# Maxima and sums over key partitions: block transposes and quadrant copies on VectorE in place of TensorE transposes

## The chip, the cores and the metric

The kernel runs on the eight cores of one Trainium2 chip, with no traffic between them. The metric is the device time of the slowest core in microseconds. A core has TensorE (matrix products, results in PSUM), VectorE, ScalarE, GpSimd (elementwise work) and SyncE (it only issues transfers). SBUF and PSUM have 128 partitions; a quadrant is 32 of them.

## The reference

An attention layer over 2048 nodes with eight heads, the adjacency added twice to the scores and zeros of it masked, then a residual and a layer norm:

```python
q = (x @ Wq).reshape(h, n, d)
k = (x @ Wk).reshape(h, n, d)
v = (x @ Wv).reshape(h, n, d)
a = jnp.einsum('hnd,hmd->hnm', q, k) * scale
a = a + spatial_encoding + edge_encoding
mask = spatial_encoding == 0.0
a = jnp.where(mask, -1000000.0, a)
a = jax.nn.softmax(a, axis=-1)
a = jnp.where(mask, 0.0, a)
out = jnp.einsum('hnm,hmd->hnd', a, v)
out = out.transpose(1, 0, 2).reshape(n, h * d)
return out @ Wout
```

Both encodings are `adj` here, and the result is `_layernorm(x + out)`. The shapes are n = 2048, d = 256, h = 8. The reshape to `(h, n, d)` is a plain one, without a transpose: head h owns 256 rows of x, and its 2048 queries and keys are those rows times eight column blocks of the weights.

## The kernel before

Each core computes 256 of the 2048 queries of every head. Heads go in four pairs (p = 0 to 3). A pair has four steps, and a step covers two of the eight key blocks. A step s of the scores makes, per pair, a group product (`g`, query times key weights), then scores (`s`) for two 128-key tiles and two heads. A scores tile is 128x512: keys in partitions, and in the free dimension 256 queries for each of two key blocks. Four steps give 16 tiles that stay in SBUF in `scores`. A step t of the values, one pair behind, takes them through `cut` (subtract the maximum), `exp`, `hi` and `lo` (a high part and a residual, since each product is made of three fp32r matmuls over high and residual parts), a transfer product `t` of probabilities with x, and the weighing `o` with the value weights into `ot_acc`. At a pair's end `ot` splits the weighted sum and `out` multiplies by `wout`.

The softmax runs over keys, which lie in partitions. VectorE keeps elementwise running maxima over the 16 tiles in `running_max` (128x1024), and GpSimd running sums of the exponentials in `running_sum`. At the end of a pair a `fold` (L872) takes the larger of the two key blocks, 128x512 left. What remains is a maximum, and later a sum, over the 128 partitions:

- `top`: TensorE transposes four 128x128 squares into a bank of the ring (`queries_first`, L777, with the identity `ident`), so that queries lie in partitions. VectorE reduces over the free dimension (L884), takes the larger of that and a floor for masked keys (L887), and copies each result over 128 columns (L888).
- `shift`: TensorE transposes those four squares back into `shift_row` in PSUM, which then holds each query's maximum in every partition. `cut` (L898) subtracts it.
- `sums`: TensorE transposes the four squares of `running_sum`, and VectorE reduces them (L908). `denom` (L913, L915, L916) adds the masked keys' part and inverts.

One list, `ITEMS`, made by `schedule`, holds the order of all work. Each engine walks it and issues what is its own, so an engine's instructions stand in the order of the list and wait in order behind one another. Products of kinds q, g, s, t, top, sums and out go through five PSUM banks (`ring`) in turn: a product waits until VectorE has read (`bank_free`) what was written there five products earlier. For `q`, `g` and `t` ScalarE copies the high part (L548) and then VectorE makes the residual and frees the bank (L837). A transfer product also waits for the residuals of its probabilities (L903 on VectorE in the first step and the last pair, L488 on GpSimd else). The weighing of a step waits for the residuals of its transfers, and the output product for those of `ot` (L920). `settled` makes VectorE wait for the instruction that it has just issued.

## Time and profile before

| | |
|---|---|
| median of 3 runs | 415.94 us (415.94 to 416.06) |
| profiled execution, span from first to last instruction, slowest core | 393.9 us |
| what lies around the span (415.94 - 393.9) | 22.0 us |
| spans of the eight cores | 392.4 to 393.9 us |
| TensorE busy | 98%, 1778 instructions |
| VectorE busy | 69% |
| ScalarE, GpSimd busy | 45%, 50% |

The profile is of one execution and records no time for it beside the span, so the 22.0 us is the difference to the median of the runs. The span is what the engines' rows describe. Busy shares are means over the whole span, and a single stretch can differ from them.

### The profile page before, as it was taken

To read this page: it belongs to the slowest core of one execution; us is meant where nothing else is said; L and a number is where in the kernel's file an instruction comes from. 1 tells how busy PE (TensorE), PEld (TensorE's weight loads), DVE (VectorE), ACT (ScalarE), POOL (GpSimd) and SP (SyncE) were. 2 spreads that over 40 slices of the span, in tenths; PEclk is the share of its full clock that TensorE was granted. 3 is DMA by queue.
4 is the path that set the end of the run, shared out by engine and by line. 5 is a ranking of instruction groups with operands and counts; after the bars stand their busy time and mean duration, and the time that the engine had idled before them with its cause. 6 is when DMAs were issued, how large, how long until landed. Compare 5 with 4: busy or idle time off the path is not lost.

```text
span 393.9 us, 4823 instructions; the slowest of 8 cores (392.4 to 393.9 us)
## 1 busy us (share of the span) xinstructions
PE 386.0 (98%) x1778; PEld 317.9 (81%) x1778; DVE 271.1 (69%) x397; ACT 178.2 (45%) x324; POOL 196.3 (50%) x133
## 2 busy tenths in 40 slices
PE   8999999999999999999999999999999999999993
PEld 6788878888888888888888888888888888878883
DVE  0888798956666587864857467786575659986555
ACT  1832317827162525734435243771615241775532
POOL 0494423693759521882654820678190942034340
PEclk9999999999999999999999999999999999999999
DMA  7833002210200120100000011020000001000000
GB/s 209 296 82 80 2 0 81 55 53 2 51 30 18 37 78 29 28 27 2 0 0 2 0 48 61 27 54 1 1 2 0 0 2 53 2 0 0 2 0 27
DMA packets 7782, 14.19 MB, mean 36 GB/s; under 512 B 848, under 2 KB 1360, under 8 KB 7760
## 3 DMA queue, kind: packets, MB, share of 16 engines
q1 hardware_dynamic: 7760, 13.90, 12.4%
q8 instruction: 14, 0.23, 0.3%
q14 instruction: 8, 0.07, 0.1%
HBM read 13.63 MB, written 0.26 MB: 35 GB/s over the span
## 4 chain that ended last, share of the span: by engine, by line
PE 94%; DVE 4%; ACT 1%; issue 0%; DVEq 0%; ACTq 0%
PE ring L601 23%; PE ring L602 22%; PE ring L603 22%; PE ot_acc L601 7%; PE ot_acc L602 7%; PE ot_acc L603 7%; PE ring L782 1%; PE ring L777 1%; PE ring L609 1%; DVE running_max L866 1%; DVE y L939 1%; DVE scores L859 1%; DVE pt L903 0%; DVE tt L837 0%; DVE scores L898 0%; PE shift_row L777 0%
## 5 line engine op out<-in xcount | busy, mean ns | idle before, releaser
L488 POOL TENSOR_TENSOR pt<-scores,pt 128x512 fp32r<-128x512 f32 x44 | 70.4, 1631 | 55.7 <-ACT pt L561 55.7
L837 DVE SCALAR_TENSOR_TENSOR tt<-ring,tt 128x512 fp32r<-128x512 f32 x72 | 49.5, 689 | 35.0 <-ACT tt L548 34.9
L837 DVE SCALAR_TENSOR_TENSOR gt<-ring,gt 128x512 fp32r<-128x512 f32 x56 | 38.3, 690 | 49.1 <-ACT gt L548 48.9
L548 ACT ACTIVATE gt<-ring 128x512 fp32r<-128x512 f32 x56 | 33.2, 596 | 84.5 <-PE ring L603 82.7
L548 ACT ACTIVATE tt<-ring 128x512 fp32r<-128x512 f32 x72 | 42.9, 599 | 60.3 <-PE ring L603 60.2
L476 POOL TENSOR_TENSOR running_sum<-running_sum,scores 128x1024 f32<-128x1024 f32 x23 | 55.2, 2399 | 11.9 <-DVE pt L903 10.9
L859 DVE TENSOR_TENSOR scores<-ring,bias 128x512 f32<-128x512 f32 x64 | 43.3, 690 | 14.1 <-PE ring L603 12.2
L601 PE MATMUL ot_acc<-tt,wv_split 128*128 128x512 f32 x128 | 50.4, 394 | 0.2 <-DVE tt L837 0.2
L601 PE MATMUL ring<-pt,xr 128*128 128x512 f32 x128 | 49.9, 390 | 0.0
L603 PE MATMUL ot_acc<-tt,wv_split 128*128 128x512 f32 x128 | 49.9, 390 | 0.0
L602 PE MATMUL ring<-pt,xr 128*128 128x512 f32 x128 | 49.8, 389 | 0.0
L603 PE MATMUL ring<-pt,xr 128*128 128x512 f32 x128 | 49.8, 389 | 0.0
L602 PE MATMUL ot_acc<-tt,wv_split 128*128 128x512 f32 x128 | 49.8, 389 | 0.0
L601 PE MATMUL ring<-qt,wk_split 128*128 128x512 f32 x124 | 48.7, 393 | 0.0
L603 PE MATMUL ring<-qt,wk_split 128*128 128x512 f32 x124 | 48.3, 390 | 0.0
L602 PE MATMUL ring<-qt,wk_split 128*128 128x512 f32 x124 | 48.3, 389 | 0.0
L601 PE MATMUL ring<-gt,xt 128*128 128x512 f32 x112 | 43.9, 392 | 0.0
L603 PE MATMUL ring<-gt,xt 128*128 128x512 f32 x112 | 43.6, 389 | 0.0
L602 PE MATMUL ring<-gt,xt 128*128 128x512 f32 x112 | 43.6, 389 | 0.0
L553 ACT ACTIVATE scores<-scores 128x512 f32<-128x512 f32 x64 | 37.5, 625 | 11.3 <-DVE scores L898 11.1
L898 DVE TENSOR_TENSOR scores<-scores,shift_row 128x512 f32<-128x512 f32 x64 | 41.1, 680 | 1.9 <-PE shift_row L777 1.6
L866 DVE TENSOR_TENSOR running_max<-running_max,scores 128x1024 f32<-128x1024 f32 x24 | 40.2, 1674 | 0.8
(130 smaller groups left out, 624.5 us busy)
## 6 DMA issues: line engine op xcount, KB each, us to landing
raw<-operands SPq DMA_DIRECT2D x28, 256.0 KB, 2.6
scores<-operands SPq DMA_DIRECT2D x12, 256.0 KB, 6.9
bias<-adj SPq DMA_DIRECT2D x8, 256.0 KB, 8.9
scores<-first SPq DMA_DIRECT2D x2, 384.0 KB, 4.6
y<-x_res SPq DMA_DIRECT2D x1, 256.0 KB, 3.0
out<-y SPq DMA_DIRECT2D x2, 128.0 KB, 2.1
```

The costliest lines, as they stand in the source:

```text
L476: nc.gpsimd.tensor_tensor(running_sum[:, :, :, :], slots_of(s, 0) if first else running_sum[:, :, :, :], slots_of(s, kt), ALU.add).then_in ...
L488: nc.gpsimd.tensor_tensor(pt[:, c, 1, :], scores[:, chunk_slot(s, c), :], pt[:, c, 0, :].bitcast(F32), ALU.subtract).then_inc(pt_ready["po ...
L548: nc.scalar.activation(dst[0], src, ACT.Copy, scale=factor).then_inc(hi_ready, 1)
L553: nc.scalar.activation(scores[:, k, :], scores[:, k, :], ACT.Exp, scale=2.0).then_inc(exp_ready, 1)
L601: nc.tensor.matmul(dst, lhs(1), rhs(0), start=first, stop=False)
L602: nc.tensor.matmul(dst, lhs(0), rhs(1), start=False, stop=False)
L603: return nc.tensor.matmul(dst, lhs(0), rhs(0), start=False, stop=last)
L609: return nc.tensor.matmul(two(bank_of(("q", 0, m))), rows_of(LOAD_NO["wq", 0])[:, kc, m * P:(m + 1) * P], x_both, start=kc == 0, stop=kc = ...
L837: nc.vector.scalar_tensor_tensor(out=dst[1], in0=src, scalar=factor, in1=dst[0].bitcast(F32), op0=ALU.mult, op1=ALU.subtract).then_inc(ban ...
L859: nc.vector.tensor_tensor(scores[:, n, :], bank_of(x), bias[:, k, :], ALU.add).then_inc(bank_free, 1)
L866: settled(nc.vector.tensor_tensor(running_max[:, hs, :, :], slots_of(s, 0)[:, hs] if first else running_max[:, hs, :, :], slots_of(s, kt)[ ...
L898: nc.vector.tensor_tensor(two(scores[:, k, :]), two(scores[:, k, :]), row, ALU.subtract).then_inc(shifted, 1)
```

## The change

The transposes on TensorE go, with the identity and the ring banks of `top` and `sums`. VectorE transposes 32x32 blocks instead. On the folded 128x512 tile (`turn`) this puts query c*32+q in partition q of each quadrant and that quadrant's 32 keys side by side in block c, for 16 blocks. A reduction over 32 columns (`peaks`) leaves 128x16: for each quadrant of keys, 32 partitions by 16 blocks of queries. `top` copies quadrants 1 to 3 beside quadrant 0, reduces over the four and the floor, copies the 32x16 result back to the other quadrants, and transposes it, each value repeated over 32 columns, into `shift_row`. The sums go the same way through `sumturn`, `sums` and `denom`, which at the end copies the inverses from 32x16 to the 128x4 that the output wants. ScalarE writes the counts of masked keys in the 32x16 form too, in four operations in place of one. The subtraction now waits for VectorE's own transpose (`top_ready`).

The diff, cut to its core:

```diff
@@ prologue, pair 0
-    items += scores_of(3) + [("fold", 0, BOTH)] + splits(("wv", 0))
-    items += [("q", 1, 0), ("q", 1, 1), ("top", 0, BOTH), g[4][0], ("shift", 0, BOTH)] + splits(("wv", 1))
+    items += scores_of(3) + [("fold", 0)] + splits(("wv", 0))
+    items += [("q", 1, 0), ("turn", 0), ("q", 1, 1), g[4][0], ("peaks", 0), ("top", 0)] + splits(("wv", 1))
@@ schedule, pairs 1 to 3
+            second = transfers(t, 1) if u else []
+            items += tail + second[:1] + ([("sumturn", p - 1)] if tail else []) + second[1:]
+            items += [("sums", p - 1)] if tail else []
...
-            items += splits(("xr", 2 * p)) + scores_of(s) + [("fold", p, BOTH)]
-            items += transfers(t, 1) + tail + splits(("xr", 2 * p + 1))
+            items += splits(("xr", 2 * p)) + scores_of(s) + [("fold", p), ("turn", p), ("peaks", p)]
+            items += tail + transfers(t, 1) + splits(("xr", 2 * p + 1))
...
-            items += [("fold", p, BOTH)] + splits(("xt", 2 * p + 2), ("xt", 2 * p + 3))
-            items += o[:3] + [("ot", p - 1, 0), ("top", p, BOTH), o[3], ("ot", p - 1, 1)]
+            items += [("fold", p), ("turn", p), ("peaks", p)] + splits(("xt", 2 * p + 2), ("xt", 2 * p + 3))
+            items += o[:3] + [("ot", p - 1, 0), ("top", p), o[3], ("ot", p - 1, 1)]
...
-            items += [("top", p, BOTH), ("denom", p - 1)] + o[:2] + [("shift", p, BOTH)] + cuts(t + 1, 0)
+            items += [("top", p), ("sumturn", p - 1), ("sums", p - 1), ("denom", p - 1)] + o[:2] + cuts(t + 1, 0)
@@ TensorE
-                elif x[0] == "top":
-                    pe.wait_ge(max_ready, CHAINS.index(x[1:]) + 1)
-                    queries_first(bank_of(x), running_max, x[2]).then_inc(bank_full, 1)
-                elif x[0] == "sums":
-                    pe.wait_ge(sums_ready, x[1] + 1)
-                    queries_first(bank_of(x), running_sum, BOTH).then_inc(bank_full, 1)
-                elif x[0] == "shift":
-                    pe.wait_ge(top_ready, CHAINS.index(x[1:]) + 1)
-                    queries_first(shift_row[:, x[2][0] * ROWS:(x[2][-1] + 1) * ROWS], running_max, x[2]
-                                  ).then_inc(shift_full, 1)
@@ VectorE
+            def turn(tile):
+
+                return nc.vector.transpose(tile[:, :, 1, :], tile[:, :, 0, :])
+
+            def reduce_squares(dst, tile, op):
+
+                return nc.vector.tensor_reduce(dst.rearrange("p (h c) -> p h c", h=PAIR),
+                                               tile[:, :, 1, :].rearrange("p h (c k) -> p h c k", k=QUAD), AX.X, op)
+
+            def gather_quadrants(tile):
+
+                for n in range(1, QUADS):
+                    last = nc.vector.tensor_copy(tile[0:QUAD, n, :], tile[quadrant(n), 0, :])
+                settled(last)
+
+            def find_top(p):
+                if p == 0:
                     dve.wait_ge(floor_ready, 1)
                 else:
+                    dve.wait_ge(masked_arg_ready, p)
+                gather_quadrants(maxima)
+                settled(nc.vector.tensor_reduce(top[0:QUAD, :], maxima[0:QUAD, :, :].rearrange("p n c -> p c n"), AX.X,
+                                                ALU.max))
+                for n in range(1, QUADS):
+                    last = nc.vector.tensor_copy(top[quadrant(n), :], top[0:QUAD, :])
+                settled(last)
+                nc.vector.transpose(shift_row[:, :].rearrange("p (c q) -> p c q", q=QUAD),
+                                    top[:, :].unsqueeze(2).broadcast_to([P, SQUARES, QUAD])).then_inc(top_ready, 1)
...
             def invert_denominators(p):
+                dve.wait_ge(sums_read, p + 1)
+                gather_quadrants(exp_sums)
                 dve.wait_ge(masked_exp_ready, p + 1)
-                settled(nc.vector.tensor_tensor(masked_part[:, :], masked[:, :], masked_exp[:, :], ALU.mult))
-                dve.wait_ge(bank_free, BANK_NO["sums", p] + 1)
-                settled(nc.vector.tensor_tensor(denom[:, :], masked_part[:, :], exp_sum[:, :], ALU.add))
-                settled(nc.vector.reciprocal(inv_denom[:, :], denom[:, :]))
+                settled(nc.vector.tensor_tensor(exp_sums[0:QUAD, QUADS, :], masked[:, :], masked_exp[:, :], ALU.mult))
+                settled(nc.vector.tensor_reduce(denom[:, :], exp_sums[0:QUAD, :, :].rearrange("p n c -> p c n"), AX.X,
+                                                ALU.add))
+                settled(nc.vector.reciprocal(inv_squares[:, :], denom[:, :]))
+                for n in range(QUADS):
+                    last = nc.vector.tensor_copy(inv_denom[quadrant(n), :],
+                                                 inv_squares.rearrange("p (t n) -> p t n", n=QUADS)[:, :, n])
+                settled(last)
@@ ScalarE
-                counts = ot_acc[:, :, 0].unsqueeze(1).broadcast_to([P, PAIR, TILES])
-                nc.scalar.activation(masked.rearrange("p (h i) -> p h i", h=PAIR), counts, ACT.Copy, scale=1.0 / BIG
-                                     ).then_inc(masked_ready, 1)
+                for n in range(QUADS):
+                    counts = ot_acc[quadrant(n), :, 0].unsqueeze(1).broadcast_to([QUAD, PAIR, TILES])
+                    last = nc.scalar.activation(masked.rearrange("p (h i n) -> p h i n", h=PAIR, i=TILES)[:, :, :, n],
+                                                counts, ACT.Copy, scale=1.0 / BIG)
+                last.then_inc(masked_ready, 1)
```

What VectorE has in a row at pair 3, from the fold of its running maxima to the first subtraction, before; `tt` are transfer residuals of the pair before, and each row is a line, an operation, output and input, and the output's shape:

```order
L872 TENSOR_TENSOR running_max<-running_max 128x2x256
L837 SCALAR_TENSOR_TENSOR tt<-ring,tt 128x2x256 x2
L908 TENSOR_REDUCE exp_sum<-ring 128x4
L884 TENSOR_REDUCE maxima<-ring 128x4
L887 TENSOR_TENSOR top<-maxima,floor 128x4
L888 COPY running_max<-top 128x2x256
L913 TENSOR_TENSOR masked_part<-masked,masked_exp 128x4
L915 TENSOR_TENSOR denom<-masked_part,exp_sum 128x4
L916 RECIPROCAL inv_denom<-denom 128x4
L898 TENSOR_TENSOR scores<-scores,shift_row 128x512 x3
```

And of the change, from the same fold (now L847) up to the reduction of the sums, their three quadrant copies and the first operation of `denom`:

```order
L847 TENSOR_TENSOR running_max<-running_max 128x2x256
L853 STREAM_TRANSPOSE running_max<-running_max 128x2x256
L857 TENSOR_REDUCE maxima<-running_max 128x16
L816 SCALAR_TENSOR_TENSOR tt<-ring,tt 128x2x256 x2
L863 COPY maxima<-maxima 32x16 x3
L872 TENSOR_REDUCE top<-maxima 32x16
L875 COPY top<-top 32x16 x3
L877 STREAM_TRANSPOSE shift_row<-top 128x512
L853 STREAM_TRANSPOSE running_sum<-running_sum 128x2x256
L857 TENSOR_REDUCE exp_sums<-running_sum 128x16
L863 COPY exp_sums<-exp_sums 32x16 x3
L901 TENSOR_TENSOR exp_sums<-masked,masked_exp 32x16
```

Two transposes, a reduction and the small copies now stand between the fold and the subtraction, the turn and the first reduction ahead of the two transfer residuals; the denominators' operations (shown next, for the end) follow, and only then the subtraction.

The second place is VectorE at the end of the program, behind the last transfer residuals. Before, from the last addition to the running sums to the second residual of the weighted sum:

```order
L926 TENSOR_TENSOR running_sum<-running_sum,scores 128x1024
L928 TENSOR_TENSOR running_sum<-running_sum 128x2x256
L908 TENSOR_REDUCE exp_sum<-ring 128x4
L920 SCALAR_TENSOR_TENSOR tt<-ot_acc,tt 128x512
L913 TENSOR_TENSOR masked_part<-masked,masked_exp 128x4
L915 TENSOR_TENSOR denom<-masked_part,exp_sum 128x4
L916 RECIPROCAL inv_denom<-denom 128x4
L920 SCALAR_TENSOR_TENSOR tt<-ot_acc,tt 128x512
```

And of the change:

```order
L920 TENSOR_TENSOR running_sum<-running_sum 128x2x256
L853 STREAM_TRANSPOSE running_sum<-running_sum 128x2x256
L857 TENSOR_REDUCE exp_sums<-running_sum 128x16
L912 SCALAR_TENSOR_TENSOR tt<-ot_acc,tt 128x512
L863 COPY exp_sums<-exp_sums 32x16 x3
L901 TENSOR_TENSOR exp_sums<-masked,masked_exp 32x16
L902 TENSOR_REDUCE denom<-exp_sums 32x16
L904 RECIPROCAL inv_squares<-denom 32x16
L906 COPY inv_denom<-inv_squares 32x4 x4
L912 SCALAR_TENSOR_TENSOR tt<-ot_acc,tt 128x512
```

The turn stands ahead of the reduction, and ten operations instead of three stand between the two residuals of the weighted sum (L920 before, L912 of the change).

## Rows read from the trace of the kernel before

**Rows 1.** The page: busy us of each engine (share of the span), instructions.
```profile
PE 386.0 (98%) x1778; PEld 317.9 (81%) x1778; DVE 271.1 (69%) x397; ACT 178.2 (45%) x324; POOL 196.3 (50%) x133
```

**Rows 2.** Timeline, TensorE, around one set of transposes: start, us, engine, line, operation.
```profile
146.21 0.60 PE L777 MATMUL ring<-ident,running_max 128*128 128x128 f32 x4
146.56 0.47 PE L601 MATMUL ot_acc<-tt,wv_split 128*128 128x512 f32 x1
146.88 0.39 PE L602 MATMUL ot_acc<-tt,wv_split 128*128 128x512 f32 x1
147.10 0.39 PE L603 MATMUL ot_acc<-tt,wv_split 128*128 128x512 f32 x1
```

**Rows 3.** Groups by line and form, VectorE: count | busy us, mean ns | idle before.
```profile
L884 DVE TENSOR_REDUCE maxima<-ring 128x4 f32<-128x512 f32 x4 | 2.7, 681 | 0.0
...
L913 DVE TENSOR_TENSOR masked_part<-masked,masked_exp 128x4 f32<-128x4 f32 x4 | 0.6, 153 | 0.0
```

**Rows 4.** Timeline, VectorE, around pair 3's maxima.
```profile
328.08 1.23 DVE L866 TENSOR_TENSOR running_max<-running_max,scores 128x1024 f32<-128x1024 f32 x1
329.34 0.69 DVE L872 TENSOR_TENSOR running_max<-running_max 128x512 f32<-128x512 f32 x1
329.95 1.35 DVE L837 SCALAR_TENSOR_TENSOR tt<-ring,tt 128x512 fp32r<-128x512 f32 x2
...
332.53 0.16 DVE L887 TENSOR_TENSOR top<-maxima,floor 128x4 f32<-128x4 f32 x1
332.73 0.43 DVE L888 COPY running_max<-top 128x512 f32<-128x512 f32 x1
...
334.25 1.88 DVE L898 TENSOR_TENSOR scores<-scores,shift_row 128x512 f32<-128x512 f32 x3 [0.59 <-PE shift_row L777]
336.20 0.69 DVE L920 SCALAR_TENSOR_TENSOR tt<-ot_acc,tt 128x512 fp32r<-128x512 f32 x1
```

**Rows 5.** Timeline, TensorE, same stretch.
```profile
336.94 0.38 PE L601 MATMUL ring<-wout_split,tt 128*128 128x256 f32 x1
...
339.91 0.40 PE L601 MATMUL ring<-pt,xr 128*128 128x512 f32 x1
```

**Rows 6.** Timelines, VectorE, ScalarE and TensorE, around pair 0's maxima.
```profile
57.65 0.69 DVE L872 TENSOR_TENSOR running_max<-running_max 128x512 f32<-128x512 f32 x1
...
61.88 2.48 DVE L898 TENSOR_TENSOR scores<-scores,shift_row 128x512 f32<-128x512 f32 x4 [1.00 <-PE shift_row L777]
...
56.95 0.60 ACT L548 ACTIVATE qt<-ring 128x512 fp32r<-128x512 f32 x1 [6.26 <-PE ring L603]
...
65.23 0.47 PE L601 MATMUL ring<-pt,xr 128*128 128x512 f32 x1
```

**Rows 7.** Timelines, VectorE, ScalarE and TensorE, around pair 1's maxima.
```profile
144.41 0.69 DVE L872 TENSOR_TENSOR running_max<-running_max 128x512 f32<-128x512 f32 x1
...
152.79 0.69 DVE L898 TENSOR_TENSOR scores<-scores,shift_row 128x512 f32<-128x512 f32 x1
...
158.22 0.69 DVE L837 SCALAR_TENSOR_TENSOR gt<-ring,gt 128x512 fp32r<-128x512 f32 x1 [0.24 <-ACT gt L548]
...
159.74 0.69 DVE L837 SCALAR_TENSOR_TENSOR gt<-ring,gt 128x512 fp32r<-128x512 f32 x1 [0.83 <-ACT gt L548]
...
154.50 0.64 ACT L553 ACTIVATE scores<-scores 128x512 f32<-128x512 f32 x1 [0.35 <-DVE scores L898]
...
159.52 0.40 PE L601 MATMUL ring<-pt,xr 128*128 128x512 f32 x1
```

**Rows 8.** Timelines, VectorE and ScalarE, at the end.
```profile
381.21 0.69 DVE L928 TENSOR_TENSOR running_sum<-running_sum 128x512 f32<-128x512 f32 x1
...
385.33 0.69 DVE L920 SCALAR_TENSOR_TENSOR tt<-ot_acc,tt 128x512 fp32r<-128x512 f32 x1 [0.33 <-ACT tt L589]
...
382.80 0.60 ACT L589 ACTIVATE tt<-ot_acc 128x512 fp32r<-128x512 f32 x1 [3.48 <-PE ot_acc L603]
```

**Rows 9.** Busy us by stretch: TensorE, loads, VectorE, ScalarE, GpSimd, then granted clock.
```profile
388.00:392.00 4.00, 0.00 (x0) 0.00 (x0) 2.97 (x10) 1.80 (x3) 0.00 (x0) 1.00 0.08 26
```

More of the change, by code:

```diff
@@ L22 @@
 TILES = ROWS // P
+QUAD = 32
+QUADS = P // QUAD
 BANK = 512
@@ L29 @@
 SLOTS = CHUNKS * PAIR
+SQUARES = BANK // QUAD
 EPS = 1e-5
@@ L139, in schedule @@
         items += sums_of(t) + ([("arg", p - 1)] if u == 0 and p > 1 else [])
-        tail = [("sumfold", p - 1), ("sums", p - 1)] if u == GROUPS - 1 else []
+        tail = [("sumfold", p - 1)] if u == GROUPS - 1 else []
         if u == 0:
@@ L197, in schedule @@
         else:
-            items += sums_of(t) + a + [("sumfold", last)] + o[:3] + [("sums", last), ("ot", last, 0), ("denom", last),
-                                                                     o[3], ("start", last), ("ot", last, 1)]
+            items += sums_of(t) + a + [("sumfold", last), ("sumturn", last), ("sums", last)] + o[:3]
+            items += [("ot", last, 0), ("denom", last), o[3], ("start", last), ("ot", last, 1)]
     return items + outs[last]
 ITEMS = schedule()
-BANKED = ("q", "g", "s", "t", "top", "sums", "out")
+BANKED = ("q", "g", "s", "t", "out")
 SPLIT = ("q", "g", "t")
@@ L341, in rows_of, with quadrant @@
             return two(raw_of(n))
+        def quadrant(n):
+            return slice(n * QUAD, (n + 1) * QUAD)
         def before_at_home(n):
@@ L770, in count_masked @@
                 last.then_inc(mask_counted, 1)
-            def queries_first(dst, tile, heads):
-                for n, h in enumerate(heads):
-                    for i in range(TILES):
-                        at = (n * TILES + i) * P
-                        last = nc.tensor.transpose(dst[:, at:at + P], tile[:, h, 0, i * P:(i + 1) * P], ident[:, :])
-                return last
             pe.wait_ge(spin_ready, 1)
```

110 lines of the change are left out of this document (43 added, 67 removed).

## The prediction

> **What bounds the kernel now.** I read the page's busy shares first, then the timelines around the change. TensorE is busy 98% of the span, VectorE 69% [rows 1]. So a microsecond of TensorE work that disappears is worth a microsecond, as long as nothing else arrives late. Then the removed work. Around one set of four transposes [rows 2] matmuls start every 0.22 to 0.23 us; the set starts at 146.21, the next matmul at 146.56 and the one after only at 146.88. From 146.21 to 146.88 is 0.67 us for a set and one matmul; less 0.23 a set costs 0.44 us. There are 12 sets (maxima, shift and sums, for each of four head pairs), so 5.3 us is the most that TensorE can give back. That is the whole prize.
>
> Next, VectorE where the added work falls. The reader is to see that 69% is an average: between 329.34 and 336.20 VectorE runs one instruction behind the other with a single wait of 0.59 us [rows 4], and the matmul at 336.94 starts 0.05 us after VectorE's residual of 336.20 ends (336.89) [rows 4, 5]. There VectorE already sets the pace. At the first pair VectorE itself waits 1.00 us for the shift's transposes before its subtraction at 61.88, and the first product of probabilities, at 65.23, needs residuals that stand behind four such subtractions [rows 6].
>
> **Unit prices.** A 128x512 operation takes 0.69 us; the next one that waits for nothing starts 0.61 us after it (329.34 to 329.95), and one that waits for its result about 0.73 us after it: 1.23 us operations are followed after 1.26 when waited for [rows 4], 0.04 more than the duration. A small operation with a wait behind it costs 0.20 us (332.53 to 332.73) [rows 4], and takes 0.15 us alone [rows 3].
> - A 32x32 block transpose of 128x512 has no row. Bounds: 0.43 us, the copy of that shape [rows 4], and 1.23 us, the operation on twice the elements [rows 4]. I take 0.69 us, what all one-element-at-a-time operations of that shape take, so 0.61 or 0.73 by what follows.
> - The reduction to 16 values: 0.68 us as the present one to four [rows 3], so 0.61 or 0.72.
> - Small copies between quadrants: 0.15 us each and 0.20 for the last, which is waited for. Bounds: 0.07 (a duration less the 0.08 by which large ones overlap) and 0.20. Three copies are 0.50, four are 0.65.
> - The reduction over 80 values: 0.16 for four [rows 4] and 1 ns for each further value (0.68 less 0.16 over 508 values), so 0.23 and the wait: 0.27. The reciprocal of 16 values 0.25.
>
> So finding the maxima of a pair becomes copies 0.50, reduction 0.27, copies 0.50, transpose 0.61: 1.88 us. The denominators become 0.50 + 0.20 + 0.27 + 0.25 + 0.65 = 1.87 us, where three operations took 0.60 (0.20 each).
>
> A rule weighed against these rows. The rows show that large operations on the same partitions overlap by 0.08 us [rows 4]; no row has an operation that changes quadrant. The Trainium skill, page "VectorE: DVE Perf Modes", section "Two Vector instructions with no wait between them", says that an instruction whose input or output starts in another quadrant than the last one's starts only when all earlier ones have finished. Every added quadrant copy is such an instruction. By overlap the copies would cost 0.07 each and the total below would be +3.3 us; by that rule they don't overlap, which is my 0.15, and it is +6.2.
>
> **The places, one by one.** In each I add VectorE's instructions in the new order from its last common instruction, the fold of the running maxima.
>
> Pair 0. Before, the fold starts at 57.65 and the first subtraction at 61.88 [rows 6]. Now: fold 0.73, residual of q 0.61, turn 0.73, residual 0.61, reduction 0.72, copies 0.50, reduction 0.27, copies 0.50, transpose 0.73 (now waited for) = 5.40, so 63.05. TensorE's product at 65.23 waits for what follows, and moves by 1.17. The 0.88 us of two removed sets is spent waiting here. **+1.17**.
>
> Pairs 1 and 2, alike. The sums' set goes, 0.44 saved: its turn fits before a residual that waits for ScalarE, and I cost it at nothing; without that cover it is 0.73. Then from the fold at 144.41 [rows 7]: fold 0.73, turn 0.73, reduction 0.72, two key residuals 1.22, residual of the weighted sum 0.61, maxima 1.88, the other residual 0.61, two of q 1.22, denominators 1.87 = 9.59, so 154.00 for the first subtraction, against 152.79: 1.21 later. Behind it queue the exponentials: ScalarE starts the second at 154.50, right after its subtraction, and runs without a gap through the copies of the next groups; VectorE's residual at 158.22 hangs on that, ends at 158.91, and frees the bank that TensorE's product at 159.52 writes (five banks, and the group is five back in the ring). It ends at 160.12 now, product at 160.17: 0.65 late. The next bank is freed by the residual at 159.74, ending 160.43, now 161.64 and 0.05 to be seen; TensorE is there at 160.17 + 6 x 0.23 = 161.55, and loses 0.14 more. Together, rounded up, 0.80, less the 0.44: **+0.36 each, +0.72**. Two sets (0.88) are again spent as waiting.
>
> Pair 3. The new order puts turn and reduction ahead of two residuals that TensorE's next weighing waits for, and both chains, maxima and sums, ahead of the first subtraction. From the fold at 329.34: fold 0.73, turn 0.73, reduction 0.72, residuals 1.22, maxima 1.88, sums turned 0.73 and reduced 0.72, denominators 1.87 = 8.60, so 337.94 against 334.25 [rows 4]: 3.69 later. What follows, three subtractions and the residual that releases the matmul at 336.94, is unchanged. TensorE waits twice: from about 329.9 until the first residual ends (329.34 + 2.18 + 0.69 = 332.21), and, its 24 matmuls done near 337.9, until 336.94 + 3.69 = 340.63. The three sets removed here only lengthen these waits. **+3.69**.
>
> The end. Fold at 381.21 [rows 8], turn: 0.73 + 0.73, reduction 0.61 to 383.28; the residual waits for ScalarE (382.80 + 0.60) and starts at 383.44 as it would; 0.61 and denominators 1.87 give 385.92 for the last residual, against 385.33: **+0.59**. The set removed there only lets TensorE wait longer.
>
> Elsewhere nothing: the four short ScalarE operations in place of one fall into the 6.26 us that ScalarE idles before 56.95 [rows 6], and their result is wanted by the maxima only; uncovered they would cost half a microsecond. GpSimd's identity matrix goes, off the path.
>
> **The sum** is 1.17 + 0.72 + 3.69 + 0.59 = 6.2 us on the profiled span of 393.9, that is 400.1. The runs' median 415.94 is 22.0 above that span; the profile has no other time of its own. 400.1 + 22.0 = 422.1.
>
> **Bounds.** Low: copies at 0.07 and transposes at 0.43. Pair 0 falls to +0.33, pair 3 to +2.2, the end to +0.2, pairs 1 and 2 to -0.7 each: +1.3, 417.2. High: transposes at 1.23, 0.54 more: two in the maxima's path in pair 0 and in each of pairs 1 and 2, three in pair 3, 0.38 past ScalarE's cover at the end. 1.08 + 2.16 + 1.62 + 0.38 = 5.2 more: 427.3.
>
> **Rivals.**
> 1. *TensorE gets its time back.* If VectorE's additions fell wholly into its idle 31%, 12 x 0.44 = 5.3 us would go: 410.7. For it: TensorE is the busy engine, and VectorE waits for ScalarE often. Against it: rows 4, without gaps. It decides at pair 3: if nothing but the sums' two sets (0.88 us) were saved elsewhere, that place may lose 0.88 before all is gone, which needs the chain of 8.60 to be under 5.8 (4.91 now); even the low prices give 7.1.
> 2. *Transposes of 4-byte elements take two passes*: 427.3, as above. Nothing in the trace speaks for or against.
> 3. *TensorE's clock falls.* It would idle 2.3 and 2.7 us around pair 3. If it ran at 1.2 instead of 2.4 GHz after the second, the 24 output matmuls from 336.94 to 339.91 [rows 5] would take 2.97 us more: 425.1. Against: after the last matmul the granted clock was still 1.00 from 388 to 392 with none running [rows 9]. The Trainium skill, page "TensorE: Matmul & The Clock Gate", section "Why this matters for your kernels", tells authors to keep idle gaps out from between bursts of matmuls, since the clock can fall in them; by that rule this rival would hold, and the trace so far speaks against it.
> 4. *All places absorb it, no gain, no loss*: within 0.2%, 415.9. It needs pair 3 to cost what the sums' sets give back, about 1 us.
>
> **Chances.** Forecast (slower by 2.5 to 9 us) 0.62; a smaller loss of 0.9 to 2.5 us 0.06; rival 2 0.12; rival 3 0.08; rival 1, wholly or by more than 0.2%, 0.08; rival 4 0.04. 0.2%, 0.8 us, is about what a measurement can tell from no change. Faster 0.08, same 0.04, slower 0.88. The range goes from the low bound to rival 2, 417.2 to 427.5, and leaves out rivals 1 and 4 and part of the tails.
>
> **What would show it.** In the new profile: the block transposes at 0.69 us; small copies starting 0.15 apart or more; TensorE's first idle time at pair 3, 2.3 and then 2.7 us, charged to VectorE residuals; between the fold and the first subtraction 5.40 (pair 0), 9.59 (1 and 2) and 8.60 us (3); VectorE busy for some 15 us more (per pair three transposes 2.07, thirteen copies 1.95, 0.21 for longer small ones, less a copy of 0.43). Wrong would be: transposes far from 0.69, copies that overlap, or a place where TensorE doesn't wait.

## The result and the profile after

The changed kernel took 423.88 us (423.5 to 423.95, 6 runs) against 415.99 of the kernel before (415.94 to 416.26, 6 runs): a ratio of 1.0189, 95% interval 1.0173 to 1.0205. That is 7.9 us more, where 6.2 was predicted.

Executions differ in how many cores are granted a lower clock, so below each time is compared with the kernel before on the same chip and among executions alike in this (for e8 the two of 420.9 us, while the median of all eight is 439.31). Where all eight cores had a mean clock near 1.00 the kernel before took 395.2 to 395.6 us. In the trace of the changed kernel cores 0 to 3, 6 and 7 have a mean near 0.92: 0.81 from 30 to 150 us and 1.00 from 200 to 340. The slowest core gives the time.

Places are read from cores near full clock: core 4 before (393.7) and core 4 after. There the change costs 9.7 us of span, a ratio of 1.025, and that is the figure to hold the ratios of e1 to e4 against, which were taken at full clock. The 7.9 us is less because in the 0.81 part TensorE waits less for VectorE: at pair 0 0.51 and 0.80 us on core 3, the slowest, against 0.94 and 1.64 on core 4.

Spans and granted clocks of three cores, after:

```profile
core 3: 422.0 us, clock 0.920
core 4: 403.4 us, clock 0.995
core 5: 401.0 us, clock 0.995
```

The page after, of core 4, beside [rows 1] (busy us, share, instructions). VectorE has 16.5 us more to do, TensorE 48 instructions fewer:

```profile
PE 384.4 (95%) x1730; PEld 314.2 (78%) x1730; DVE 287.6 (71%) x457; ACT 178.4 (44%) x327; POOL 195.7 (49%) x131
```

VectorE's new groups, after, core 4 (count | busy us, mean ns | idle before); they answer to [rows 3]:

```profile
L877 DVE STREAM_TRANSPOSE shift_row<-top 128x512 f32<-128x512 f32 x4 | 2.9, 726 | 0.1
L853 DVE STREAM_TRANSPOSE running_max<-running_max 128x512 f32<-128x512 f32 x4 | 2.8, 708 | 0.1
L857 DVE TENSOR_REDUCE maxima<-running_max 128x16 f32<-128x512 f32 x4 | 2.7, 683 | 0.1
L906 DVE COPY inv_denom<-inv_squares 32x4 f32<-32x4 f32 x16 | 2.6, 160 | 0.3
L863 DVE COPY maxima<-maxima 32x16 f32<-32x16 f32 x12 | 2.0, 165 | 0.2
L872 DVE TENSOR_REDUCE top<-maxima 32x16 f32<-32x80 f32 x4 | 1.1, 283 | 0.1
```

Timeline of VectorE and TensorE at pair 3, after, core 4, beside [rows 4, 5]. The bracket is idle time and what ended it:

```profile
332.81 0.69 DVE L847 TENSOR_TENSOR running_max<-running_max 128x512 f32<-128x512 f32 x1
333.54 0.71 DVE L853 STREAM_TRANSPOSE running_max<-running_max 128x512 f32<-128x512 f32 x1
...
335.00 1.29 DVE L816 SCALAR_TENSOR_TENSOR tt<-ring,tt 128x512 fp32r<-128x512 f32 x2
335.75 0.50 PE L599 MATMUL ot_acc<-tt,wv_split 128*128 128x512 f32 x1 [2.34 <-DVE tt L816]
336.32 0.52 DVE L863 COPY maxima<-maxima 32x16 f32<-32x16 f32 x3
...
338.51 0.71 DVE L853 STREAM_TRANSPOSE running_sum<-running_sum 128x512 f32<-128x512 f32 x1
...
342.04 1.88 DVE L885 TENSOR_TENSOR scores<-scores,shift_row 128x512 f32<-128x512 f32 x3
343.90 0.69 DVE L912 SCALAR_TENSOR_TENSOR tt<-ot_acc,tt 128x512 fp32r<-128x512 f32 x1
...
344.65 0.47 PE L599 MATMUL ring<-wout_split,tt 128*128 128x256 f32 x1 [3.17 <-DVE tt L912]
```

VectorE has no gap, and TensorE stands 2.34 and 3.17 us for it. Right behind, the clock (same core; busy us of TensorE, loads, VectorE, ScalarE, GpSimd, then granted clock, transfers). 0.50 is 1.2 GHz:

```profile
344.00:346.00 2.00, 1.35 (x7) 1.35 (x8) 2.00 (x4) 2.00 (x5) 0.00 (x0) 0.70 0.00 0
346.00:348.00 2.00, 2.00 (x11) 2.00 (x11) 0.39 (x1) 1.94 (x4) 0.00 (x0) 0.50 0.00 0
```

Pair 0, after, beside [rows 6]; fold to first subtraction is 5.57 us, before 4.23:

```profile
57.56 0.69 DVE L847 TENSOR_TENSOR running_max<-running_max 128x512 f32<-128x512 f32 x1
...
63.13 2.48 DVE L885 TENSOR_TENSOR scores<-scores,shift_row 128x512 f32<-128x512 f32 x4
...
66.47 0.47 PE L599 MATMUL ring<-pt,xr 128*128 128x512 f32 x1 [1.64 <-DVE pt L890]
```

Pair 1, after, beside [rows 7]. The output weights, `wout_split`, are split by ScalarE (high part) and GpSimd (residual) for the second outputs:

```profile
145.17 0.69 DVE L847 TENSOR_TENSOR running_max<-running_max 128x512 f32<-128x512 f32 x1
...
148.80 0.47 PE L599 MATMUL ring<-xt,wq_split 128*128 128x512 f32 x1 [0.32 <-DVE xt L810]
...
155.44 0.69 DVE L885 TENSOR_TENSOR scores<-scores,shift_row 128x512 f32<-128x512 f32 x1
...
157.69 0.61 ACT L539 ACTIVATE wout_split<-raw 128x512 fp32r<-128x512 f32 x1
...
158.38 1.28 POOL L451 TENSOR_TENSOR wout_split<-raw,wout_split 128x512 fp32r<-128x512 f32 x1 [17.00 <-ACT wout_split L539]
...
159.76 0.36 PE L599 MATMUL ring<-wout_split,tt 128*128 128x256 f32 x1 [0.74 <-issue]
...
160.86 0.69 DVE L816 SCALAR_TENSOR_TENSOR gt<-ring,gt 128x512 fp32r<-128x512 f32 x1 [0.24 <-ACT gt L544]
...
161.61 0.50 PE L599 MATMUL ring<-pt,xr 128*128 128x512 f32 x1 [0.18 <-DVE gt L816]
...
162.39 0.69 DVE L816 SCALAR_TENSOR_TENSOR gt<-ring,gt 128x512 fp32r<-128x512 f32 x1 [0.84 <-ACT gt L544]
...
163.14 0.50 PE L599 MATMUL ring<-pt,xr 128*128 128x512 f32 x1
```

TensorE meets two gates here. The output matmul at 159.76 starts 0.10 us after GpSimd's residual ends (159.66), and is 1.74 us later than before. Behind it the transfer products at 161.61 and 163.14 each start 0.06 us after VectorE's group residual (161.55 and 163.08) frees their bank, and there the lateness grows to 2.41 us, where it stays. So the banks of the ring close last. GpSimd's residual before, core 4, ended at 156.96, well ahead of its outputs:

```profile
155.67 1.29 POOL L455 TENSOR_TENSOR wout_split<-raw,wout_split 128x512 fp32r<-128x512 f32 x1 [15.60 <-ACT wout_split L543]
```

The end, after, beside [rows 8]:

```profile
390.32 0.69 DVE L920 TENSOR_TENSOR running_sum<-running_sum 128x512 f32<-128x512 f32 x1
...
395.32 0.69 DVE L912 SCALAR_TENSOR_TENSOR tt<-ot_acc,tt 128x512 fp32r<-128x512 f32 x1
396.16 0.36 PE L599 MATMUL ring<-wout_split,tt 128*128 128x256 f32 x1 [1.19 <-DVE tt L912]
```

I set the start of each kind of product side by side in both traces, core 4, and took the lateness that each place adds. The last column is experiment e9 (core 7), explained below:

| place | predicted | changed | e9 |
|---|---|---|---|
| pair 0 | +1.17 | +1.30 | +1.36 |
| pair 1, with the sums' set | +0.36 | +1.10 | -0.18 |
| pair 2, with the sums' set | +0.36 | +1.13 | -0.18 |
| pair 3, up to the first output product | +3.69 | +4.23 | +4.00 |
| slower matmuls behind it (clock) | 0 | +1.38 | 0.00 |
| the end | +0.59 | +0.90 | +0.66 |
| sum | +6.2 | +10.0 | +5.7 |

The sum is that of core 4; its span grew by 9.7. On core 5 (401.0 against 393.9) the clock fell under the weighing instead, which only shortened the wait behind it (1.54 us), so it pays nothing for the clock; the rest of its difference to core 4 is an earlier start by about 1.2 us.

### The profile page after: what moved, and what is told of

It is laid out like the page before. It is cut to its first block, busy times and chain, and to the rows that moved or that the text cites. A ratio compares the mean times of both kernels' runs of the same rounds, so it can differ in the third digit from the quotient of the medians.

```text
span 421.8 us, 4783 instructions; the slowest of 8 cores (401.0 to 422.0 us)
## 1 busy us (share of the span) xinstructions
PE 404.5 (96%) x1730; PEld 332.4 (79%) x1730; DVE 287.2 (68%) x457; ACT 178.9 (42%) x327; POOL 195.4 (46%) x131
## 4 chain that ended last, share of the span: by engine, by line
PE 84%; DVE 11%; ACT 3%; issue 2%; DVEq 0%; ACTq 0%
PE ring L599 21%; PE ring L601 21%; PE ring L600 21%; PE ot_acc L599 6%; PE ot_acc L600 6%; PE ot_acc L601 6%; DVE running_max L842 1%; DVE scores L885 1%; DVE scores L838 1%; PE ring L771 1%; DVE tt L912 1%; PE ring L607 1%; ACT pt L557 1%; DVE shift_row L877 1%; DVE running_max L847 1%
## 5 line engine op out<-in xcount | busy, mean ns | idle before, releaser
L599 PE MATMUL ot_acc<-tt,wv_split 128*128 128x512 f32 x128 | 51.4, 402 | 2.4 <-DVE tt L816 2.3
L599 PE MATMUL ring<-pt,xr 128*128 128x512 f32 x128 | 51.8, 405 | 1.2 <-DVE pt L890 0.8
L599 PE MATMUL ring<-qt,wk_split 128*128 128x512 f32 x124 | 51.3, 414 | 0.5 <-DVE qt L816 0.5
L601 PE MATMUL ring<-pt,xr 128*128 128x512 f32 x128 | 51.3, 401 | 0.0
L600 PE MATMUL ring<-pt,xr 128*128 128x512 f32 x128 | 51.3, 400 | 0.0
L601 PE MATMUL ot_acc<-tt,wv_split 128*128 128x512 f32 x128 | 51.2, 400 | 0.0
L600 PE MATMUL ot_acc<-tt,wv_split 128*128 128x512 f32 x128 | 51.2, 400 | 0.0
L600 PE MATMUL ring<-qt,wk_split 128*128 128x512 f32 x124 | 51.0, 411 | 0.0
L601 PE MATMUL ring<-qt,wk_split 128*128 128x512 f32 x124 | 50.9, 411 | 0.0
L599 PE MATMUL ring<-gt,xt 128*128 128x512 f32 x112 | 45.7, 408 | 0.0
L601 PE MATMUL ring<-gt,xt 128*128 128x512 f32 x112 | 45.7, 408 | 0.0
L600 PE MATMUL ring<-gt,xt 128*128 128x512 f32 x112 | 45.7, 408 | 0.0
L842 DVE TENSOR_TENSOR running_max<-running_max,scores 128x1024 f32<-128x1024 f32 x24 | 39.0, 1626 | 0.8
```

The costliest lines, as they stand in the source:

```text
L599: nc.tensor.matmul(dst, lhs(1), rhs(0), start=first, stop=False)
L600: nc.tensor.matmul(dst, lhs(0), rhs(1), start=False, stop=False)
L601: return nc.tensor.matmul(dst, lhs(0), rhs(0), start=False, stop=last)
L842: settled(nc.vector.tensor_tensor(running_max[:, :, :, :], slots_of(s, 0) if s % GROUPS == 0 else running_max[:, :, :, :], slots_of(s, kt) ...
```

## The experiments

**The order at pair 3 (e1, e2).** Is it the amount of VectorE work or its place? e1 moves turn and reduction of the maxima behind the two transfer residuals:

```diff
-            items += splits(("xr", 2 * p)) + scores_of(s) + [("fold", p), ("turn", p), ("peaks", p)]
-            items += tail + transfers(t, 1) + splits(("xr", 2 * p + 1))
+            items += splits(("xr", 2 * p)) + scores_of(s) + [("fold", p)]
+            items += tail + transfers(t, 1) + splits(("xr", 2 * p + 1)) + [("turn", p), ("peaks", p)]
```

> At pair 3 VectorE makes the two transfer residuals before the turn and the first reduction; nothing else moves. Theory A (the amount of VectorE work between the fold and the first subtraction decides, 9.2 us in the changed kernel): TensorE's first wait of 2.3 us goes, its second grows by as much, and the output products start where they did; within 0.3 us of the changed kernel (1.0189 of before), or up to 1.5 us slower if the longer single wait makes the granted clock fall under the output products on more cores. Theory B (the order decides: residuals that TensorE needs stand behind others): the 1.6 us by which its weighing was late come back, 1.015 of before.

406.02 us against 395.64, ratio 1.0265 (1.0248 to 1.0281). In the trace, core 3, the first wait shrinks and the second takes it over:

```profile
334.43 0.50 PE L599 MATMUL ot_acc<-tt,wv_split 128*128 128x512 f32 x1 [0.88 <-DVE tt L816]
...
344.66 0.39 PE L599 MATMUL ring<-wout_split,tt 128*128 128x256 f32 x1 [4.47 <-DVE tt L912]
```

The weighing is 1.45 us earlier than in the changed kernel, the outputs 0.12, the end 0.17, as theory A said. The order ahead of the copies is worth next to nothing: what stands before the outputs sets them.

e2 is e1 with the sums' chain behind the residuals of the weighted sum:

```diff
-            items += [("top", p), ("sumturn", p - 1), ("sums", p - 1), ("denom", p - 1)] + o[:2] + cuts(t + 1, 0)
+            items += [("top", p)] + o[:2] + cuts(t + 1, 0)
...
-                      ("cut", t + 1, 3), ("ot", p - 1, 1)]
+                      ("cut", t + 1, 3), ("ot", p - 1, 1), ("sumturn", p - 1), ("sums", p - 1), ("denom", p - 1)]
```

> As the run before, and also the sums' turn, reduction and denominators of pair 3 (3.5 us of VectorE) stand behind the four subtractions and both residuals of the weighted sum. Theory A: the wait before the output products shrinks by 3.5 us, but VectorE is without gaps until the next weighing, so the 3.5 us come back in front of the probabilities' residuals and the output additions; what is gained is the clock fall under the output products (0 to 1.5 us) and at most 1 us of former idle time: 0.5 to 2.5 us faster than the changed kernel, 1.013 to 1.018 of before. Theory B: 5 us faster than the changed kernel, 1.007 of before.

404.83 us, 1.0241 (1.0226 to 1.0256). Core 0:

```profile
340.98 0.39 PE L599 MATMUL ring<-wout_split,tt 128*128 128x256 f32 x1 [0.99 <-DVE tt L912]
...
346.38 0.47 PE L599 MATMUL ring<-pt,xr 128*128 128x512 f32 x1 [2.26 <-DVE pt L890]
```

```profile
348.00:350.00 2.00, 2.00 (x7) 1.59 (x6) 1.96 (x5) 0.60 (x1) 0.00 (x0) 0.53 0.00 0
```

The outputs start 3.63 us earlier than in the changed kernel and run at full clock, which saves another 1.50. The wait of 2.26 us behind them takes back 2.4. Then the clock falls, to 0.53 and 0.61 between 348 and 352 us, and takes back 1.9. The end gains 0.83, within theory A. So the work moved lands on the next wait, and that wait brings the lower clock along.

**The order at pairs 1 and 2 (e3).** Key residuals ahead of the turn, denominators behind two subtractions:

```diff
-            items += [("fold", p), ("turn", p), ("peaks", p)] + splits(("xt", 2 * p + 2), ("xt", 2 * p + 3))
+            items += [("fold", p)] + splits(("xt", 2 * p + 2), ("xt", 2 * p + 3)) + [("turn", p), ("peaks", p)]
...
-            items += [("q", p, 0), ("q", p, 1), ("denom", p - 2), ("cut", t, 0),
-                      ("out", p - 2, 0, 0), ("cut", t, 1), ("exp", t, 0), ...
+            items += [("q", p, 0), ("q", p, 1), ("cut", t, 0), ("cut", t, 1),
+                      ("denom", p - 2), ("out", p - 2, 0, 0), ("exp", t, 0), ...
```

> At pairs 1 and 2 the key residuals go ahead of the turn, and the denominators go behind the first two subtractions, in front of the output additions. Theory A for these pairs (the denominators delay the exponentials, and behind them on ScalarE the high part of an output weight, for which TensorE's third output product waits, and the group residuals): the wait of 0.3 us for a key residual and those of 0.7 and 0.2 us behind the groups go, 1.1 to 1.9 us per pair, so 2.2 to 3.8 us faster than the changed kernel, 1.010 to 1.014 of before. Rival: the output additions, late themselves now, hold the banks instead, and nothing changes (1.019).

407.57 us, 1.0309 (1.0293 to 1.0325): slower, which I had not expected. The trace, core 5, VectorE, GpSimd and TensorE:

```profile
155.43 1.29 POOL L451 TENSOR_TENSOR wout_split<-raw,wout_split 128x512 fp32r<-128x512 f32 x1 [14.42 <-ACT wout_split L539]
155.55 2.77 DVE L906 COPY inv_denom<-inv_squares 32x4 f32<-32x4 f32 x4
156.68 1.27 POOL L484 TENSOR_TENSOR pt<-scores,pt 128x512 fp32r<-128x512 f32 x1
...
158.90 0.50 PE L599 MATMUL ring<-qt,wk_split 128*128 128x512 f32 x1 [1.62 <-DVE y L931]
```

The four copies of the inverse, 0.68 us in the changed kernel where GpSimd is idle, take 2.77 beside two GpSimd residuals. The output additions stand behind them, and TensorE waits 1.62 us for a bank that these free. The residual of `wout_split` is early here (156.72), and pair 1 still ends later than in the changed kernel.

**Doubling the gather copies of the maxima (e4).**

```diff
                 gather_quadrants(maxima)
+                gather_quadrants(maxima)
```

> The three quadrant copies that gather the maxima are made twice in each pair, 0.52 us more of VectorE in four places. Theory A (the chain on VectorE sets the time at all four): 0.5 us each, 2.1 us slower than the changed kernel, 1.024 of before. Rival (small copies are covered by waits for other engines in pairs 1 and 2): 1.0 us, 1.021.

409.71 us, 1.0356 (1.034 to 1.0373), more than the copies explain. In core 4 the six copies take 1.07 us, twice 0.52. TensorE is later by 0.52 us at pair 0 and by 0.55 to 0.6 at the end of each of pairs 1 and 2 and at the outputs of pair 3, so a longer chain shows in full at all four places, as theory A said. TensorE's wait at pair 0 grows from 1.64 to 2.16; behind that the clock falls there too, which it had not done:

```profile
67.17 0.47 PE L599 MATMUL ring<-pt,xr 128*128 128x512 f32 x1 [2.16 <-DVE pt L891]
```

```profile
70.00:72.00 2.00, 2.00 (x6) 1.54 (x5) 1.46 (x3) 2.00 (x5) 2.00 (x2) 0.50 0.00 0
```

The price of a copy on the path is as predicted, and half a microsecond more waiting made the end of pair 0 3.49 us late instead of 1.31.

**What makes the copies wait (e5, e9).** e5 is e3 with the gather copies and the copies of the inverse as operations on two inputs (the second kind is shown):

```diff
-                    last = nc.vector.tensor_copy(inv_denom[quadrant(n), :], part)
+                    last = nc.vector.tensor_tensor(inv_denom[quadrant(n), :], part, part, ALU.max)
```

> Edit: e3_pairs12_order with the gather copies and the copies of the inverse written as VectorE operations with two inputs (maximum of a tile with itself) in place of one-input copies. In e3 the four copies of the inverse took 2.77 us together (up to 1220 ns each) while GpSimd ran, against 157 to 164 ns each in the changed kernel, where GpSimd stood idle. Theory A (one-input copies wait for the running GpSimd instruction, two-input operations do not): the four take at most 0.9 us together in the same place, which gives back 2 us in each of pairs 1 and 2, and the time is 402.0 to 404.5 us, 3 to 5 us under e3 (407.6) and 1 to 2.5 us under the changed kernel on this chip. Theory B (their small strided tiles are slow beside any GpSimd work, whatever the operation): the four still take over 2 us and the time stays at 406.5 to 408.5 us. Theory C (the time of e3 was lost elsewhere): the four become short and the time stays at 406.5 or more.

425.71 us against 416.15: 1.023. My theory A fell, the four are as slow (core 2):

```profile
154.68 1.29 POOL L451 TENSOR_TENSOR wout_split<-raw,wout_split 128x512 fp32r<-128x512 f32 x1 [14.43 <-ACT wout_split L539]
154.79 2.76 DVE L908 TENSOR_TENSOR inv_denom<-inv_squares 32x4 f32<-32x4 f32 x4
```

e9 takes the reciprocal four times, straight into the quadrants: one input from SBUF, and no copy.

```diff
-                settled(nc.vector.reciprocal(inv_squares[:, :], denom[:, :]))
                 for n in range(QUADS):
-                    last = nc.vector.tensor_copy(inv_denom[quadrant(n), :],
-                                                 inv_squares.rearrange("p (t n) -> p t n", n=QUADS)[:, :, n])
+                    last = nc.vector.reciprocal(inv_denom[quadrant(n), :],
+                                                denom.rearrange("p (t n) -> p t n", n=QUADS)[:, :, n])
```

> Edit: e3_pairs12_order with the copies of the inverse gone: the reciprocal is taken four times, straight from the 32-partition denominators into each quadrant (one SBUF input, and no copy). In e3 and e5 the four copies took 2.76 us while two GpSimd residuals ran, as one-input copies and as two-input operations alike. Theory A (a VectorE operation with two SBUF inputs, or a plain copy between SBUF tiles, cannot start while a GpSimd instruction runs; other one-input operations can, as the 128x512 reductions do, 0.68 us beside GpSimd as without it): the four reciprocals take 0.6 to 1.0 us together beside the same residuals, and the time is 402.5 to 404.5 us at full clock, ratio to the kernel before 1.017 to 1.023, against 1.031 of e3. Theory B (any small operation that changes quadrant stands behind GpSimd): they take over 2 us and the ratio is 1.028 to 1.033.

401.07 us against 395.23, 1.0148 (1.0132 to 1.0163), 6 us better than e3 and more than expected. Core 7:

```profile
155.03 0.72 DVE L905 RECIPROCAL inv_denom<-denom 32x4 f32<-32x4 f32 x4
155.19 1.29 POOL L451 TENSOR_TENSOR wout_split<-raw,wout_split 128x512 fp32r<-128x512 f32 x1 [14.42 <-ACT wout_split L539]
```

Beside the kind of operation only the one reciprocal ahead of the copies is gone, so it is neither the quadrants nor the size. With that, pairs 1 and 2 together gain 0.36 us instead of losing 2.23 (last column of the table), 1.3 us a pair, which is what theory A of e3 had priced at 1.1 to 1.9. The surplus over my expectation is the clock: in e5 it fell behind the outputs of pair 3 (1.5 us), in e9 only under the weighing, ahead of a wait.

**The clock (e6, e7).** e6 fills TensorE's waits at pair 3 with spare matmuls into a free bank:

```diff
+                    if x == ("o", STEPS - GROUPS - 1, 0, 0):
+                        spare(7)
                     weigh(x)
...
+                if p == PAIRS - 2:
+                    spare(11)
                 pe.wait_ge(ot_ready, p * KC + 1)
```

> Edit: the changed kernel with spare matmuls into a free PSUM bank in TensorE's two long waits at pair 3: 7 (about 1.5 us) ahead of the first weighing and 11 (about 2.4 us) ahead of the output products; waits there were 2.34 and 3.17 us. Nothing else is moved. Theory A (the granted clock fell to 0.50 under the output products because TensorE stood still in those waits, which cost 1.48 us on core 4 and part of it on others): the granted clock stays at 1.00 from 330 to 352 us, the weighing and the output products start as late as before within 0.3 us, and the time is 0.7 to 1.6 us under the changed kernel (ratio about 0.996 to 0.998). Theory B (the fall has another cause, or its cost lies wholly in waits anyway): the ratio to the changed kernel is within 0.1% of 1 or above it. Both together would leave the changed kernel's other losses as they are, 6 us or more over the kernel before.

> The changed kernel itself, unedited, on this chip, as the base for the others. Both theories: 402 to 405 us at full clock against 395.6 of the kernel before, a ratio of 1.017 to 1.024. If the end of the weighing and the outputs of pair 3 show a granted clock of 0.50 again, the fall is of this kernel and not of one chip or one execution.

423.25 us against 424.29 for the changed kernel on the same chip (before 416.15), or 422.79 against 424.0 and 424.04 in the executions most alike in clock. Core 2 of e6, over the stretch that held 0.70 and 0.50 before:

```profile
344.00:346.00 2.00, 2.00 (x19) 2.00 (x18) 1.65 (x4) 1.97 (x4) 0.00 (x0) 1.00 0.00 0
```

Core 2 starts 1.4 us earlier than core 4 of the changed kernel. With that taken off, every product up to the first output is within 0.06 us, and the first product behind the outputs is 1.50 us earlier. The clock's share of the loss is shown, and standing still is its cause.

**Only pairs 1 and 2 (e8, e10).** e8 is the kernel before with maxima of pairs 1 and 2 and sums of pairs 0 and 1 on VectorE, the sums finished ahead of the last scores:

```diff
+ON_DVE = (1, 2)
...
-            items += [("fold", p, BOTH)] + splits(("xt", 2 * p + 2), ("xt", 2 * p + 3))
-            items += o[:3] + [("ot", p - 1, 0), ("top", p, BOTH), o[3], ("ot", p - 1, 1)]
+            items += [("fold", p, BOTH)] + splits(("xt", 2 * p + 2), ("xt", 2 * p + 3)) + [("turn", p), ("peaks", p)]
+            items += o[:3] + [("ot", p - 1, 0), ("vtop", p), o[3], ("ot", p - 1, 1)]
```

> Edit: the kernel before, with the maxima of pairs 1 and 2 alone, and the sums of pairs 0 and 1 alone, found on VectorE; pairs 0 and 3 keep TensorE's transposes, and so do the last two sums. In pairs 1 and 2 the residuals of the next keys go ahead of the transposes and the denominators behind two subtractions (as in e3), two-input operations stand for the copies, and the maxima are handed to the masked argument by four small operations behind the chain. Theory A (the change costs where TensorE waits for the chain, at pairs 0 and 3 and at the end, and what pairs 1 and 2 lost was the order and the copies): sums save 0.45 us each, TensorE's transposes of pairs 1 and 2 save about 1.2 us each of TensorE's time, pairs 0 and 3 and the end are as before: 392.0 to 394.5 us, a ratio of 0.991 to 0.997. Theory B (in pairs 1 and 2, too, VectorE's added 8 us of work per pair set the time, by whichever order): 396 to 399 us, a ratio of 1.001 to 1.008.

420.9 us against 416.15, 1.011, and 400.1 us of span on its core 2 near full clock, against 392.4 to 393.9 before: worse than theory B. Core 2, the longest of TensorE's three new waits at pair 1 (the others are 1.45 and 0.86 us):

```profile
153.33 0.39 PE L615 MATMUL ring<-wout_split,tt 128*128 128x256 f32 x1 [2.23 <-DVE tt L987]
```

Its maxima, handed on by four two-input operations, stood behind GpSimd as well (3.39 us for four small ones):

```profile
162.56 3.39 DVE L901 TENSOR_TENSOR top<-top_q 32x4 f32<-32x4 f32 x4
163.19 2.39 POOL L490 TENSOR_TENSOR running_sum<-scores 128x1024 f32<-128x1024 f32 x1
```

e10 leaves the sums on TensorE and lets GpSimd hand the maxima on:

```diff
+                    for n in range(QUADS):
+                        alone(nc.gpsimd.tensor_scalar(minus_top[quadrant(n), :], squares_of(top_q[0:QUAD, :], n), -2.0,
+                                                      None, ALU.mult))
```

> Edit: the kernel before with the maxima of pairs 1 and 2 alone on VectorE, in the order of e3 for those pairs. All sums, and the maxima of pairs 0 and 3, stay on TensorE; the denominators are as before, so no copies of an inverse; the maxima are handed to the masked argument by four small GpSimd operations. Against e8_only_pairs12 this takes 2.9 us of VectorE's work per pair out of the way of the last scores, and the four copies that stood 3.4 us behind GpSimd. Theory A (e8 lost its 3 us per pair to that work and those copies): the time is 394.0 to 396.5 us at full clock, ratio 0.996 to 1.002, for TensorE saves 0.45 us a pair and VectorE has 2 us more to do. Theory B (the longer chain on VectorE delays TensorE in these pairs whatever stands around it): 1 to 2 us per pair, 397.5 to 399.5 us, ratio 1.005 to 1.010.

395.64 us against 395.23, 1.0012 (1.0003 to 1.0021): no change by the 0.2% of the prediction. TensorE's freed time at pair 1 is there as a new wait (core 4), and every product from there on starts within 0.03 us of where it did, with the core's earlier start of 0.5 us taken off:

```profile
150.88 0.39 PE L635 MATMUL ring<-wout_split,tt 128*128 128x256 f32 x1 [0.67 <-DVE tt L991]
```

**All mends together (e11)**: e2's, e3's and e9's edits, and spare matmuls (3, 3, 8) in the three waits at pair 3.

> Edit: the changed kernel with all that helped or should help in the other runs: the order of e1, e2 and e3, the reciprocals of e9, and spare matmuls in TensorE's three waits at pair 3 (3 ahead of the weighing, 3 ahead of the outputs, 8 ahead of the transfers behind them) against the fall of the clock. Theory A (the losses are separate and add): e2 alone was 404.8 us; pairs 1 and 2 give back 0.5 to 1 us each, the clock 1.4 us: 401.0 to 403.0 us, ratio 1.013 to 1.019, still slower than before, because the dearer maxima chains at pairs 0 and 3 and the dearer last denominators remain. Theory B (VectorE is so full there that what one order gives back another place loses): 403.5 us or more, ratio 1.020 or more. A result at or under the kernel before would refute my account, by which the added VectorE work cannot be hidden at pairs 0 and 3.

400.54 us, 1.0132 (1.0114 to 1.0151), half a microsecond under e9 and a little under theory A's 401.0 to 403.0. Of its 5.2 us by the same ledger (core 5), 1.40 are pair 0, 3.42 pair 3, 0.65 the end, and pairs 1 and 2 give back 0.3; the granted clock stays 1.00 from 328 to 348. It beats the changed kernel, not the kernel before.

## Why the prediction was right, and where it was not

- *What bounds.* Right: TensorE's freed time shows up as waiting at each maxima chain, and VectorE's longer queue sets how long. The sums' sets alone are gained (0.47 us where nothing waits), and rival 1 (410.7) had nothing to stand on, as [rows 4] said.
- *Unit prices.* A block transpose was put at 0.69 us and is 0.71; the reduction 0.68 and 0.68; copies 0.15 and 0.165, the next starting 0.18 later; 80 values 0.23 and 0.28. Copies don't overlap: three take 0.52. Nor does the first copy overlap the 128x512 operation ahead of it: it starts 0.71 to 0.73 us after that one (148.57 to 149.28 at pair 1), where the sums took 0.61. The rule of the Trainium skill weighed there (page "VectorE: DVE Perf Modes", section "Two Vector instructions with no wait between them") agrees with the trace, and rival 2, two passes for 4-byte elements, fell with 0.71.
- *Pair 0.* +1.17 against +1.30, from a chain of 5.40 against 5.57.
- *Pair 3.* +3.69 against +4.23. The chain of 8.60 is 9.23: denominators 2.06 instead of 1.87, maxima 2.19 instead of 1.88, 0.10 ahead of the first copy, the rest in hundredths. The first wait, predicted as 2.3, is 2.34; the second, predicted as 2.7, is 3.17.
- *The end.* +0.59 against +0.90, again by the denominators (2.05) and by the 0.73 from the residual to the copy behind it (392.54 to 393.27) that I had taken as 0.61.
- *Pairs 1 and 2.* This step failed in size: +0.36 each, and +1.10 and +1.13 came. The gate that I followed, the ring's banks, is the one that closes last. What was too small is the chain ahead of it. From the fold to the first subtraction it took 10.27 instead of 9.59: maxima 2.19 instead of 1.88, denominators 2.05 instead of 1.87, and 0.10 twice ahead of a first copy. Before it was 8.40, so the subtraction is 1.87 later and not 1.21. The 0.80 that I had for 1.21 becomes 1.46 with these 0.66, and the slower second matmul behind TensorE's wait (0.33 us after the first, not 0.22) adds 0.11: 1.57, less the 0.47 of the sums' set, is the 1.10. On the way there is a gate that I overlooked: ScalarE's high part of the output weights stands behind the second exponential, and GpSimd's residual of it held the outputs back 0.90 us. [rows 7] had no row of `wout_split`, though the trace did. It adds nothing to the end of the pair, since the transfer products behind it wait for their banks anyway, and in e3 the residual was early and the loss larger. e9 takes the loss away by moving the denominators behind two subtractions; this brings the first subtraction, and with it both gates, forward.
- *Rival 3, the clock,* had 0.08 and is part of what happened: 1.4 to 1.5 us on core 4, where 2.97 had been priced for all 24 outputs, for the clock was back at about 348.1. I argued from a row at the end of the program, where no matmul followed; a clock is only paid for by the work behind the wait. And the row was of one core. On core 6 of the same trace the clock had fallen in that stretch (0.71, shown below), which speaks for the rival. The Trainium skill, page "TensorE: Matmul & The Clock Gate", section "Why this matters for your kernels", advises against idle gaps between bursts of matmuls, and e6 agrees with it.
- *The base.* The 22.0 us that I called "around the span" are not around it: with all cores near full clock 395.64 us go with a slowest span of 393.9. The rest is the lower clock of the cores that gave the time.
- *The number.* That 422.1 came so near to 423.88 is in part luck. The sum of 6.2 was made of rows at full clock, and there the same places cost 8.7 us on core 4, with 1.4 of the clock on top. The 2.5 us between 6.2 and 8.7 are 0.13 at pair 0, 1.51 at pairs 1 and 2, 0.54 at pair 3 and 0.31 at the end, most of it small operations priced too low. The lower clock of the slowest cores, which hid some of TensorE's waits, brought the difference back to 7.9.

The kernel before, core 6, the stretch of [rows 9], beside rival 3:

```profile
388.00:392.00 4.00, 0.00 (x0) 0.00 (x0) 2.15 (x7) 1.50 (x3) 0.00 (x0) 0.71 0.19 66
```

Left open: what decides whether the clock falls under the weighing or under the outputs, which differs from core to core with waits of the same length (2.34 us).

## What to carry to other kernels

Where an engine's queue is full at the hand-over, moving work onto it costs nearly its whole length there, whatever its mean busy share, and freeing the busy engine buys only new waiting (e10). Order helps where work that nobody waits for stands ahead of work that is waited for: denominators moved behind two subtractions gave back 1.3 us a pair (e9), while at pair 3 the same kind of move met the next wait (e2). Many small operations need a price of their own, with the step into and out of another quadrant, since here 0.1 to 0.3 us too little at each place made most of the error. Follow every operand of each product behind a longer chain, and then ask which gate closes last: one that holds a product back need not be the one that sets the time. And when a kernel gains waits of two microseconds on TensorE, price the matmuls behind them at the lower clock, and look at that clock on more than one core.

## What the runs showed of the hardware

- Small VectorE operations stood behind running GpSimd instructions: copies from SBUF to SBUF (e3, four in 2.77 us instead of 0.68) and operations with two SBUF inputs (e5, 2.76; e8, 3.39). Four reciprocals, one input, did not (e9, 0.72 for four, three of them begun beside GpSimd). The Trainium skill, page "SBUF — State Buffer", section "Who interferes with whom", says that VectorE and GpSimd share a pair of ports, that a plain copy in a two-port mode holds it for the whole instruction, that an instruction with two SBUF inputs contends with a GpSimd instruction that reads SBUF, and that one with a single SBUF input outside those modes doesn't contend. These runs agree.
- The granted clock fell to 0.50 behind TensorE's waits of 3.17 us (changed kernel, core 4), of 2.16 (e4, where 1.64 had left it at 1.00) and, on e9's core 7, of 2.34; behind 2.26 (e2, core 0) it was 0.53 and 0.61. The same 2.34 left it at 1.00 on core 4 of the changed kernel. With spare matmuls in the waits of pair 3 it stayed at 1.00 there (e6, e11).
